# Four-layer preactivation megakernel: last stage's steps in a new order, Toeplitz blocks in four small buffers

## The chip, the cores and the metric

One Trainium2 chip, one NeuronCore of it. The metric is device time in microseconds from launch to end. Five engines work at once, each through its own queue in program order: TensorE (PE), VectorE (DVE), ScalarE (ACT), GpSimd (POOL) and SyncE (SP), which here only issues DMAs. They are ordered against each other by semaphores alone.

## The reference, cut to what matters

x is [256, 256, 7, 7] in float32: 256 images, 256 channels, 49 positions. Four residual layers follow one another, each on a group-normalised input; the first three stand here by what they do, since the change touches the second and the last two.

```python
x = x + L0(gn(x))   # 1x1 convolution with gathered weight rows
x = x + L1(gn(x))   # linear attention: qkv, depthwise 5x5 (w_dw), grouped pointwise, 16 heads, projection, batch norm
x = x + L2(gn(x))   # gate: for each of 32 channel groups, from the position with the largest channel sum
x = x + L3(gn(x))   # attention over positions, x + gamma * o

# L2, for one group v [8 channels, 49 positions]
idx = argmax(v.sum(0)); q = v[:, idx]; gap = v.mean(1)
sim = (q @ v) * D(idx) * zero + (gap @ v) * one       # D: two Gaussians of the distance to idx
ctx = (sim - mean(sim)) / (std(sim) + 1e-5) * weight + bias
out = x * sigmoid(ctx)

# L3
f, g, h = Wq @ x, Wk @ x, Wv @ x
beta = softmax(f.T @ g, over its first axis); out = gamma * (h @ beta) + x
```

## The kernel before

The work is cut into 16 chunks of 16 images, [128 channels, 2 halves, 784 columns]. After a short set-up (`setup_phase`) there are two stages.

**Stage two of the program, `layer_one_phase`**, does L0 and L1 in steps g: 16 passes of 8 steps on the first set of heads, then 16 passes on the second. Every engine has a function for one step (`pe_step`, `v_step`, `a_step`, `sp_step`). The depthwise 5x5 convolution is done as a matmul with a Toeplitz block of 49 x 49 for each channel. Its unit is a fill: six channels, `pe_fill` (L415 to L428), result in `p_dw`, copied out by ACT (`a_fill`, L694). There are 256 fills, 0 to 127 among the steps 68 to 122 and 128 to 255 among the steps 133 to 176. A fill needs two things in SBUF:

- `q2`, the inputs of four fills, which POOL gathers (`pool_gather`, L834) from `qd`; `qd` holds 16 fills, is single, and is loaded by SP in four DMAs (`sp_load_qd`, L824) at the third fill of the 16 before, that is at a fill F with F % 16 == 2;
- `tw`, the Toeplitz blocks, loaded by SP (`sp_load_tw`, L837 to L843): twice the same block for the two images of a pair, each as a DMA of 48 rows and one of 1 row, so four DMAs for a block.

A `tw` block holds `SB_FILLS` = 4 fills and there are two buffers. SP loads block F/4 + 1 when it comes to a fill F with F % 4 == 0, behind a wait for the fills before F (`dw_mm`). SP's queue also carries the stores and reloads of chunks, the loads of `agg_scratch` (L863) and the `qd` loads, all in program order; a wait of SP holds back all that is behind it.

**The last stage, `gate_and_attention_phase`**, does L2 and L3 in 21 rounds. Each engine has a function for one round (`v_round`, `pe_round`, `a_round`, `g_round`, `sp_round`), which is a list written out by hand: `run(v_prod, 2)` does the step `v_prod` for the chunk that entered 2 rounds ago. So five or six chunks are under way at once, and the order of a list, round after round, is the order of that engine's queue. No barrier stands between rounds. The steps that the prediction speaks of:

- DVE: `v_find` (argmax: `best`, `hot`, `last`), `v_hot` (`hot_exact`), `v_picked` and `v_qv` (the picked column), `v_prod` (`prod` = chunk x column, 1568 columns wide), `v_sim` (four small steps on `sim`), `v_max` (row maximum `smx` and its negative `neg_max`, for the softmax), `v_coef_rows`, `v_coef` (`coef`, `base`), `v_share` (`srec`, `share`), `v_zg` (gated and normalised chunk), `v_x4` (the result);
- POOL: `g_deviation` (`sstd`), `g_weighed`, `g_root` (`rstd`, and then a wait until DVE's `coef_rows` are written), `g_gapped` (1568 columns), `g_rest` twice (784), `g_probs` (`sc`, 784, behind DVE's `share`);
- PE: `pe_sim` (`p_stat<-prod`), whose result DVE's `sim` waits for, and the matmuls of the attention.

What orders `neg_max` against POOL in the kernel before and after is this wait:

```python
            done(g.tensor_tensor(rstd[:, :], var[:, :], W["minus_half"][:, 0:NQ], ALU.pow), "rstd_ok")
            wait(g, "coef_rows", 2 * it + 2)
```

Of the kernel before, what the change touches and what calls it, by code (L numbers as in the profile page):

```python
# [13 lines left out]
S = HW * HW  # L14
# [9 lines left out]
PR = 2 * S  # L24
# [167 lines left out]
def layer_one_phase(nc, bass, mybir, ins, W, dram, chunks):  # L192
# [8 lines left out]
    with ctx:  # L201
        def sb(name, shape):
            return ctx.enter_context(nc.sbuf_tensor(name, shape, f32))
# [4 lines left out]
        def sem(name):  # L208
            return ctx.enter_context(nc.semaphore(name))
# [6 lines left out]
        xb = sb("xb", [128, 2, KT, COLS])  # L216
        qd = sb("qd", [PR, NP // 2, QB_CH, 2])
        q2 = sb("q2", [PR, Q2, 2 * DB_CH, NP // 2, 2])
        tw = sb("tw", [PR, 2, 2, SB_CH, S])
        agg_out = sb("agg_out", [128, 2, DB_CH, PR])  # L220
        pwbd = sb("pwbd", [128, MT, 128])
        o = sb("o", [128, 2, 2, COLS])
# [37 lines left out]
        xb_st = [sem("xb_st0"), sem("xb_st1")]  # L260
        raw_st = [sem("raw_st0"), sem("raw_st1")]
        qd_in, q2_ok = sem("qd_in"), sem("q2_ok")
        tw_in = [sem("tw_in0"), sem("tw_in1")]
        agg_st = [sem("agg_st0"), sem("agg_st1")]
        ag_in = [sem("ag_in0"), sem("ag_in1")]
        pw_in, ones_ok, blank_ok = sem("pw_in"), sem("ones_ok"), sem("blank_ok")
# [9 lines left out]
        dw_mm, dw_ev = sem("dw_mm"), sem("dw_ev")  # L276
# [18 lines left out]
        FILLS = 3 * C // 6  # L295
# [120 lines left out]
        def pe_fill(pe, F):  # L416
            h, f = F // FILLS, F % FILLS
            U, SB = F // DB_FILLS, F // SB_FILLS
            if F % DB_FILLS == 0:
                pe.wait_ge(q2_ok, 2 * (U + 1))  # L420
            if F % SB_FILLS == 0:
                pe.wait_ge(tw_in[SB % 2], 64 * (SB // 2 + 1))
            wait(pe, dw_ev, F)
            for s in range(3):
                for cp in range(2):
                    mm = pe.matmul(p_dw[NP * cp:NP * cp + NP, PR * s:PR * s + PR], q2[:, U % Q2, DB_CH * cp + 3 * (f % DB_FILLS) + s, :, :].rearrange("r w q -> r (w q)"),  # L426
                                   tw[:, SB % 2, :, 6 * (F % SB_FILLS) + 2 * s + cp, :], start=True, stop=True)
# [408 lines left out]

        def sp_load_tw(sp, SB):  # L837
            sb_ = SB % (FILLS // SB_FILLS)
            wait(sp, dw_mm, SB_FILLS * (SB - 1))
            for i in range(2):  # L840
                for p0, p1 in ((0, S - 1), (S - 1, S)):
                    sp.dma_start(tw[S * i + p0:S * i + p1, SB % 2, i, :, :],
                                 ins["w_toep"][p0:p1, SB_CH * sb_:SB_CH * sb_ + SB_CH, :]).then_inc(tw_in[SB % 2], 16)  # L843

        def sp_load_agg(sp, c, m):

# [20 lines left out]
        def sp_step(sp, g):  # L867
            c, u = g // UN, g % UN
            if g % 4 == 0 and 4 <= g <= GA:
                sp_store_raw(sp, (g - 4) // UN, (g - 4) // 4 % 2)  # L870
            if u == 1 and 0 <= c - 2 < chunks:
                sp_store_part(sp, c - 2)
            if u == 5 and chunks <= c < NP2:
                sp_load_part(sp, c)
            if u == 2 and chunks <= c - 3 < NP2:
                sp_store_gate(sp, c - 3 - chunks)
            if u == 3 and 0 <= c and c + 2 < chunks:
                sp_load_x(sp, c + 2)
            if g == GA - 3:
                for m in range(MT):  # L880
                    sp_load_agg(sp, 0, m)
            if 1 <= u <= MT and 1 <= c - chunks + 1 < chunks:
                sp_load_agg(sp, c - chunks + 1, u - 1)
            for F in fills.get(g, ()):
                if F % SB_FILLS == 0 and F // SB_FILLS + 1 < 2 * FILLS // SB_FILLS and F > 0:
                    sp_load_tw(sp, F // SB_FILLS + 1)
                QB = F // QB_FILLS + 1
                if F % QB_FILLS == 2 and QB % (FILLS // QB_FILLS) > 0:
                    for part in range(QD_PARTS):
                        sp_load_qd(sp, QB, part)  # L890
# [50 lines left out]
def gate_and_attention_phase(nc, bass, mybir, W, z2_dram, out, ins, chunks):  # L941
# [11 lines left out]
    with ctx:  # L953
        def sb(name, shape, dt=f32):
            return ctx.enter_context(nc.sbuf_tensor(name, shape, dt))
# [4 lines left out]
        def sem(name):  # L960
            return ctx.enter_context(nc.semaphore(name))
# [316 lines left out]
        def v_round(v, at):  # L1278

            def run(step, age, *more):  # L1280
                if at[age] is not None:
                    step(v, at[age], *more)

            run(v_var, 3)
            run(v_picked, 2, 1)
            run(v_coef_rows, 3)
            run(v_max, 4)
            run(v_gate_r, 3)
            run(v_qv, 2)
# [8 lines left out]
            run(v_zg, 3, 1)
            run(v_dist, 1)
            run(v_context, 2)  # L1300
            run(v_picked, 1, 0)
            run(v_gate, 2)
            run(v_x4, 4, 0)
            run(v_find, 0)
            run(v_x4, 4, 1)
            run(v_g, 3)
            run(v_moment, 2)
# [114 lines left out]
        def pe_round(pe, at):  # L1422
            def run(step, age, *more):
                if at[age] is not None:
                    step(pe, at[age], *more)

            run(pe_turn, 4)
            run(pe_sums, 0)
            run(pe_hot, 1, 0)
            run(pe_out, 4, 0)  # L1430
            run(pe_out, 4, 1)
            run(pe_fg, 3)
            run(pe_hot, 1, 1)
            run(pe_hh, 3, 0)
            run(pe_scores, 3)
            run(pe_hh, 3, 1)
            run(pe_coef, 2)
            run(pe_hh, 3, 2)
            run(pe_gate, 2, 0)
            run(pe_hh, 3, 3)  # L1440
            run(pe_sim, 1)
            run(pe_gap, 0)
            run(pe_gate, 2, 1)
# [80 lines left out]
        def a_round(a, at):  # L1524
            def run(step, age, *more):
                if at[age] is not None:
                    step(a, at[age], *more)

            run(a_hh, 4, 0)
            run(a_rest, 4, 0)  # L1530
            run(a_rest, 4, 1)
            run(a_exp, 4, 0)
            run(a_hh, 4, 1)
            run(a_exp, 4, 1)
            run(a_rest, 4, 2)
            run(a_hh, 4, 2)
            run(a_square, 0)
            run(a_hh, 4, 3)
            run(a_sim_square, 2)
            run(a_gap, 1)  # L1540
            run(a_beta, 4)
            run(a_gauss, 1)
            run(a_tanh, 2)
            run(a_rest, 4, 3)
            run(a_sums, 0)
            run(a_gate2, 2)
            run(a_f, 3, 0)
            run(a_f, 3, 1)
# [47 lines left out]
        def g_round(g, at):  # L1596
            def run(step, age, *more):
                if at[age] is not None:
                    step(g, at[age], *more)

            run(g_deviation, 2)
            run(g_weighed, 2)
            run(g_root, 2)
            run(g_gapped, 0)
            run(g_rest, 3, 0)
            run(g_rest, 3, 1)
            run(g_probs, 3)
# [213 lines left out]
```

## Time and profile before

| | us |
|---|---|
| median of 3 runs | 2010.16 |
| lowest, highest | 2007.31, 2023.47 |
| profiled execution, its own time | 2015.16 |
| its span, first to last instruction | 2013.4 |
| PE, DVE, ACT, POOL busy in the span | 1721.6, 1293.5, 972.2, 290.5 |
| mean granted TensorE clock | 0.950 |

The profile is one execution. Times count from the start of the span. Busy time leaves out register, branch, semaphore and DMA-issuing instructions. An idle time in square brackets is what the engine waited just before an instruction, with what ended the wait; a wait for several semaphores is put down to the one that came last. The stage with the fills ends at about 1593 us, the last stage begins there.

### The profile page before, as it was taken

The numbers are of one execution on the slowest core, as the hardware profiler recorded it, in microseconds if no ns is written. First come the engines' busy times: TensorE is split into PE (matmuls) and PEld (weight loads), VectorE is DVE, ScalarE is ACT, GpSimd is POOL, SyncE is SP. The second block draws the span as 40 slices with busy tenths as digits, with TensorE's granted clock in tenths as the row PEclk, the third lists the DMA queues.
The fourth block names the chain that finished last, engine by engine and source line by source line (L and its number), as shares of the span: only waits on it lengthen the run. The fifth ranks groups of instructions, "written<-read, shape, count | busy, mean of one in ns | idle before, by whom it ended". The sixth has DMA issues, their size and how long they took to land. (4 is left out here: it accounts for less than half of the span.)

```text
span 2013.4 us, 43093 instructions
## 1 busy us (share of the span) xinstructions
PE 1721.6 (86%) x16396; PEld 1152.4 (57%) x16396; DVE 1293.5 (64%) x2887; ACT 972.2 (48%) x2581; POOL 290.5 (14%) x269
## 2 busy tenths in 40 slices
PE   2689999999999999998778788899988368888888
PEld 1355555555565555655556566666666246666666
DVE  4677777776455655534234434787787489999984
ACT  0354554554445444554333434554454146666666
POOL 1000000001111011101111111000000134444442
PEclk9899999999999999999888889999999679999989
DMA  3112222227676576458987897654461401122101
GB/s 104 41 65 81 81 81 88 98 100 192 195 207 178 156 215 193 150 162 215 243 202 213 215 261 215 170 150 127 127 161 49 154 1 66 65 71 85 56 33 49
DMA packets 200362, 267.51 MB, mean 133 GB/s; under 512 B 108696, under 2 KB 160032, under 8 KB 200160
## 3 DMA queue, kind: packets, MB, share of 16 engines
q1 hardware_dynamic: 189760, 225.95, 39.6%
q10 hardware_dynamic: 10240, 38.54, 6.3%
q8 instruction: 134, 2.20, 0.5%
q14 instruction: 68, 0.56, 0.1%
q0 software_dynamic: 160, 0.26, 0.0%
HBM read 149.11 MB, written 115.61 MB: 131 GB/s over the span
## 5 line engine op out<-in xcount | busy, mean ns | idle before, releaser
L499 DVE TENSOR_TENSOR vk<-p_vk,mask_vo 128x512 f32<-128x512 f32 x256 | 176.5, 689 | 471.0 <-PE p_vk L392 471.0
L426 PE MATMUL p_dw<-tw,q 98*64 98x98 f32 x3072 | 196.1, 264 | 93.3 <-ACT agg_out L694 38.6
L834 POOL COPY q<-qd 98x768 f32<-98x768 f32 x128 | 109.7, 895 | 1085.2 <-DMA qd<-qkv_scratch 786.1
L667 ACT ACTIVATE half_b<-p_qkv 98x384 f32<-98x384 f32 x256 | 134.2, 524 | 241.5 <-PE p_qkv L351 228.2
L426 PEld LDWEIGHTS p_dw<-tw,q 98*64 98x64 f32 x3072 | 146.1, 141 | 157.5 <-issue 61.1
L694 ACT ACTIVATE agg_out<-p_dw 128x294 f32<-128x294 f32 x256 | 106.9, 417 | 260.1 <-PE p_dw L426 243.1
L452 PE MATMUL p_g<-o,w_proj 128*128 128x392 f32 x512 | 207.1, 530 | 3.4 <-DVE var L555 2.9
L351 PE MATMUL p_qkv<-w_qkv,half_a 128*98 128x384 f32 x512 | 191.1, 497 | 6.7 <-DVE half_a L571 6.7
L351 PE MATMUL p_qkv<-w_qkv,z_odd 128*98 128x384 f32 x512 | 190.8, 496 | 1.8 <-DVE z_odd L571 1.8
L404 PE MATMUL p_out<-vk,qr 128*49 128x136 f32 x2048 | 171.1, 288 | 8.6 <-DVE oN L514 5.5
L711 ACT ACTIVATE o<-p_turn 128x196 f32<-128x196 f32 x256 | 85.4, 334 | 167.0 <-PE p_turn L413 165.8
L1400 PE MATMUL p_b<-wv,zg 128*98 128x256 f32 x512 | 125.0, 387 | 14.5 <-ACT hh L1514 11.3
L413 PE MATMUL p_turn<-ident,oN 128*128 128x128 f32 x512 | 111.9, 302 | 19.4 <-ACT qr L686 18.8
L404 PEld LDWEIGHTS p_out<-vk,qr 128*49 128x49 f32 x2048 | 110.6, 125 | 24.4 <-issue 10.0
L452 PEld LDWEIGHTS p_g<-o,w_proj 128*128 128x128 f32 x512 | 91.9, 200 | 56.3 <-issue 16.7
L673 ACT ACTIVATE vT<-half_b,image_of 98x256 f32<-98x256 f32 x256 | 124.1, 536 | 0.0
L392 PEld LDWEIGHTS p_vk<-vT,kT 98*32 98x32 f32 x4096 | 71.0, 109 | 88.5 <-issue 84.0
L392 PE MATMUL p_vk<-vT,kT 98*32 98x66 f32 x4096 | 113.0, 227 | 3.3 <-DVE vk L503 3.2
L514 DVE TENSOR_TENSOR oN<-p_out,rden 128x256 f32<-128x256 f32 x256 | 108.6, 424 | 8.8
L351 PEld LDWEIGHTS p_qkv<-w_qkv,half_a 128*98 128x98 f32 x512 | 80.1, 172 | 56.4 <-issue 45.9
L351 PEld LDWEIGHTS p_qkv<-w_qkv,z_odd 128*98 128x98 f32 x512 | 80.2, 172 | 51.3 <-issue 45.7
L673 ACT ACTIVATE vT<-p_qkv,image_of 98x256 f32<-98x256 f32 x256 | 106.9, 474 | 0.0
(212 smaller groups left out, 3112.9 us busy)
## 6 DMA issues: line engine op xcount, KB each, us to landing
qkv_scratch<-half_b SPq DMA_DIRECT2D x32, 1176.0 KB
qd<-qkv_scratch SPq DMA_DIRECT2D x64, 588.0 KB
agg_scratch<-agg_out ACTq DMA_DIRECT2D x128, 294.0 KB, 6.0
tw<-in_w_toep SPq DMA_DIRECT2D x128, 220.5 KB
half_a<-agg_scratch SPq DMA_DIRECT2D x48, 392.0 KB, 6.8
half_b<-agg_scratch SPq DMA_DIRECT2D x48, 392.0 KB, 6.9
half_a<-in_x SPq DMA_DIRECT2D x16, 784.0 KB, 4.6
x_scratch<-xb SPq DMA_DIRECT2D x16, 784.0 KB, 4.8
```

The costliest lines, as they stand in the source:

```text
L351: mm = pe.matmul(p_qkv[r][0:PR, 0:QKV], z[c % 2][:, t, PR * w:PR * w + PR], W["w_qkv"][:, t, QKV * e:QKV * e + QKV], start=(t == 0), stop= ...
L392: mm = pe.matmul(p_vk[32 * c:32 * c + 32, 2 * VC * pr:2 * VC * pr + 2 * VC], kT[:, G % 2, pr, 32 * c:32 * c + 32], vT[:, G % 2, pr, :, c, ...
L404: mm = pe.matmul(out_of[64 * i:64 * i + S, pr, 0:VO], qr[:, G % 4, at:at + S], vk[:, G % 2, pr, i, :], start=True, stop=True)
L413: mm = pe.transpose(turned_of[:, pr, 0:128], oN[:, G % 2, pr, :], W["ident"][:, :])
L426: mm = pe.matmul(p_dw[NP * cp:NP * cp + NP, PR * s:PR * s + PR], q2[:, U % Q2, DB_CH * cp + 3 * (f % DB_FILLS) + s, :, :].rearrange("r w q ...
L452: mm = pe.matmul(bank[:, 0:HALF], W["w_proj"][:, q0 + e, 128 * m:128 * m + 128], o[:, n % 2, e, HALF * h:HALF * h + HALF], start=(e == 0), ...
L499: v.tensor_tensor(dst[:, :, 0:128].rearrange("p k (c n) -> p k c n", c=HC), src[:, :, 0:2 * D].unsqueeze(2).to_broadcast([128, 4, HC, 2 * D]),
L514: v.tensor_tensor(oN[:, G % 2, :, :].rearrange("p r (h d) -> p r h d", h=8), out_of[:, :, 0:128].rearrange("p r (h d) -> p r h d", h=8), r ...
L667: a.activation(raw[:, e, g % 4, :, r], p_qkv[r][0:PR, 0:QKV], ACT.Copy).then_inc(raw_ev, 1)
L673: a.activation(vT[:, G % 2, :, i, :, 0:2 * D], src.rearrange("r q (c n) -> r q c n", c=HC), ACT.Copy, scale=W["image_of"][:, i:i + 1]).the ...
L834: g.tensor_copy(q2[:, U % Q2, DB_CH * cp:DB_CH * cp + DB_CH, :, :].rearrange("r n w q -> r w n q"), qd[:, :, at:at + DB_CH, :]).then_inc(q ...
L1400: mm = pe.matmul(p_b[0:PR, n % 2, C * q:C * q + C], two_images(zg[it % Z3S][:, t, :], 2 * n + q), wv[:, t, :], start=(t == 0), stop=(t == ...
```

## The change

It has two parts.

**The order of the last stage.** The lists of `v_round`, `pe_round`, `a_round` and `g_round` are written in a new order. Most ages go up by one, which alone moves nothing: the lists of after begin at another place of the cycle. What remains are moves within the round. On DVE, `dsum`, `hot` and `max` move ahead of `coef_rows`; `picked` of the second half, which stood between `var` and `coef_rows`, moves behind `gate_r`; `share` moves ahead of `prod`; `gate` moves behind `find`. On POOL, `probs` moves ahead of the two `rest`. On PE, the two `out` move ahead of `sums`, and `gap` ahead of `sim`. No step is added or taken away.

**The Toeplitz buffers.** `tw` has four buffers of two fills in place of two of four, the same bytes in SBUF. SP loads a block at each F with F % 2 == 0, for the fills F + 6 and F + 7, in place of F + 4 to F + 7 at each F with F % 4 == 0. A block's four DMAs move half as much; there are twice as many.

```diff
-QB_FILLS, SB_FILLS, DB_FILLS = 16, 4, 4
+QB_FILLS, SB_FILLS, DB_FILLS = 16, 2, 4
+TW_SLOTS = 4
...
-        tw = sb("tw", [PR, 2, 2, SB_CH, S])
+        tw = sb("tw", [PR, TW_SLOTS, 2, SB_CH, S])
...
-                pe.wait_ge(tw_in[SB % 2], 64 * (SB // 2 + 1))
+                pe.wait_ge(tw_in[SB % TW_SLOTS], 64 * (SB // TW_SLOTS + 1))
...
-            wait(sp, dw_mm, SB_FILLS * (SB - 1))
+            wait(sp, dw_mm, SB_FILLS * (SB + 1 - TW_SLOTS))
...
-                if F % SB_FILLS == 0 and F // SB_FILLS + 1 < 2 * FILLS // SB_FILLS and F > 0:
-                    sp_load_tw(sp, F // SB_FILLS + 1)
+                if F % SB_FILLS == 0 and F // SB_FILLS + TW_SLOTS - 1 < 2 * FILLS // SB_FILLS and F > 0:
+                    sp_load_tw(sp, F // SB_FILLS + TW_SLOTS - 1)
...
-            run(v_prod, 2)
-            run(v_share, 4)
+            run(v_share, 4)
+            run(v_prod, 2)
```

DVE's queue in a full round of the last stage, from `var` to the wide step behind it. Before:

```order
L1204 TENSOR_SCALAR var<-var 128x4
L1136 TENSOR_TENSOR pick<-z_3,p_rows 128x784
L1222 TENSOR_TENSOR std<-var,rstd 128x4
L1223 TENSOR_TENSOR rstd_of<-rstd,quarter 128x16
L1224 SCALAR_TENSOR_TENSOR coef_rows<-mean,rstd_of 128x16
L1226 SCALAR_TENSOR_TENSOR coef_rows<-std,quarter 128x16
L1256 TENSOR_REDUCE smx<-p_a 98x8
L1259 TENSOR_SCALAR neg_max<-smx 98x8
L1210 SCALAR_TENSOR_TENSOR gate_r<-gate,rstd 128x196
L1140 TENSOR_REDUCE qv<-pick 128x32
```

and after, where line numbers are higher by one:

```order
L1205 TENSOR_SCALAR var<-var 128x4
L1119 TENSOR_TENSOR hot_exact<-hot,last 128x196
L1257 TENSOR_REDUCE smx<-p_a 98x8
L1260 TENSOR_SCALAR neg_max<-smx 98x8
L1223 TENSOR_TENSOR std<-var,rstd 128x4
L1224 TENSOR_TENSOR rstd_of<-rstd,quarter 128x16
L1225 SCALAR_TENSOR_TENSOR coef_rows<-mean,rstd_of 128x16
L1227 SCALAR_TENSOR_TENSOR coef_rows<-std,quarter 128x16
L1211 SCALAR_TENSOR_TENSOR gate_r<-gate,rstd 128x196
L1137 TENSOR_TENSOR pick<-z_3,p_rows 128x784
```

`neg_max` stood behind the `coef_rows` for which POOL waits before it starts `gapped`; it now stands ahead of them.

Further on in the same round, from `base` on, DVE before:

```order
L1236 TENSOR_TENSOR base<-coef,gate_mean 128x32
L1146 TENSOR_TENSOR prod<-z_3,qv 128x1568
L1264 RECIPROCAL srec<-ssm 98x8
L1265 TENSOR_SCALAR share<-srec,gamma 98x8
L1151 TENSOR_TENSOR dsum<-gauss 128x196
L1252 TENSOR_TENSOR zg<-z_2,p_rows 128x784
L1162 SCALAR_TENSOR_TENSOR sim<-p_stat,half_zero,dsum 128x196
L1165 TENSOR_TENSOR sim<-sim,gap_sim 128x196
```

and DVE after:

```order
L1237 TENSOR_TENSOR base<-coef,gate_mean 128x32
L1265 RECIPROCAL srec<-ssm 98x8
L1266 TENSOR_SCALAR share<-srec,gamma 98x8
L1147 TENSOR_TENSOR prod<-z_3,qv 128x1568
L1253 TENSOR_TENSOR zg<-z_2,p_rows 128x784
L1163 SCALAR_TENSOR_TENSOR sim<-p_stat,half_zero,dsum 128x196
L1166 TENSOR_TENSOR sim<-sim,gap_sim 128x196
```

`share`, for which POOL's `sc` waits, now stands ahead of `prod`. POOL's queue after, in the same round (before, `sc` stood behind the two `rest`):

```order
L1572 TENSOR_TENSOR rstd<-var,minus_half 128x4
L1554 TENSOR_TENSOR gapped<-z_4,gate_gap 128x1568
L1593 TENSOR_TENSOR sc<-sc,share 98x784
L1586 TENSOR_TENSOR rest<-zg,coef 128x784
L1589 TENSOR_TENSOR rest<-rest,base 128x784
```

So the two `rest` now run behind `sc`, that is behind `prod` and not ahead of it.

SP's queue around a load of `qd` in the second half of the fills. Before (each pair of `tw` rows stands twice for a block, shown once):

```order
L863 DMA half_a<-agg_scratch 128x8x98
L824 DMA qd<-qkv_scratch 98x8x192 x4
L842 DMA tw<-in_w_toep 48x1176
L842 DMA tw<-in_w_toep 1x1176
L863 DMA half_a<-agg_scratch 128x8x98
```

and after:

```order
L843 DMA tw<-in_w_toep 48x588
L843 DMA tw<-in_w_toep 1x588
L825 DMA qd<-qkv_scratch 98x8x192 x4
L864 DMA half_b<-agg_scratch 128x8x98
L843 DMA tw<-in_w_toep 48x588
L843 DMA tw<-in_w_toep 1x588
L864 DMA half_b<-agg_scratch 128x8x98
```

The block for the ninth and tenth of 16 fills is now issued just ahead of `qd` and the one for the eleventh and twelfth behind it; before, the block for the ninth to twelfth stood behind it.

## Rows read from the trace of the kernel before

**Rows 1.** Busy time by stretch: us, PE, PEld, DVE, ACT, POOL, clock, DMA share, GB/s.
```profile
1700.00:1800.00 100.00, 87.59 (x814) 63.75 (x816) 93.97 (x189) 68.19 (x219) 46.37 (x35) 1.00 0.19 66
...
930.00:1260.00 330.00, 262.20 (x3303) 196.16 (x3301) 123.24 (x305) 129.86 (x363) 53.28 (x64) 0.90 0.89 227
```

**Rows 2.** POOL's timeline in the last stage: start us, us, what, idle before.
```profile
1648.22 1.01 POOL L1571 TENSOR_TENSOR rstd<-var,minus_half 128x4 f32<-128x4 f32 x1 [3.28 <-DVE var L1204]
...
1791.40 2.82 POOL L1553 TENSOR_TENSOR gapped<-z,gate_gap 128x1568 f32<-128x1568 f32 x1 [0.78 <-DVE coef_rows L1226]
1794.18 1.69 POOL L1585 TENSOR_TENSOR rest<-zg,coef 128x784 f32<-128x784 f32 x1
1795.95 1.50 POOL L1588 TENSOR_TENSOR rest<-rest,base 128x784 f32<-128x784 f32 x1
1799.66 1.54 POOL L1592 TENSOR_TENSOR sc<-sc,share 98x784 f32<-98x784 f32 x1 [2.21 <-DVE share L1265]
...
1931.07 1.01 POOL L1571 TENSOR_TENSOR rstd<-var,minus_half 128x4 f32<-128x4 f32 x1 [4.55 <-DVE var L1204]
...
2001.96 1.50 POOL L1592 TENSOR_TENSOR sc<-sc,share 98x784 f32<-98x784 f32 x1 [12.45 <-DVE share L1265]
```

**Rows 3.** Three DVE lines: duration in ns, least, median and longest.
```profile
L1259 DVE TENSOR_SCALAR neg_max<-smx x16: 172/2006/2009, 1650.8 to 1997.1; 98x8 f32<-98x8 f32 x16
L1236 DVE TENSOR_TENSOR base<-coef,gate_mean x16: 193/1107/1220, 1634.0 to 1981.6; 128x32 f32<-128x32 f32 x16
L1109 DVE TENSOR_TENSOR hot<-sums,best x16: 363/672/683, 1603.9 to 1926.1; 128x196 f32<-128x196 f32 x16
```

**Rows 4.** DVE's timeline in one full round of the last stage.
```profile
1792.24 2.00 DVE L1259 TENSOR_SCALAR neg_max<-smx 98x8 f32<-98x8 f32 x1
1794.16 0.35 DVE L1210 SCALAR_TENSOR_TENSOR gate_r<-gate,rstd 128x196 f32<-128x196 f32 x1
...
1797.42 1.78 DVE L1146 TENSOR_TENSOR prod<-z,qv 128x1568 f32<-128x1568 f32 x1
1799.12 0.19 DVE L1264 RECIPROCAL srec<-ssm 98x8 f32<-98x8 f32 x1
1799.35 0.23 DVE L1265 TENSOR_SCALAR share<-srec,gamma 98x8 f32<-98x8 f32 x1
1799.48 0.36 DVE L1151 TENSOR_TENSOR dsum<-gauss 128x196 f32<-128x196 f32 x1
...
1800.64 0.42 DVE L1162 SCALAR_TENSOR_TENSOR sim<-p_stat,half_zero,dsum 128x196 f32<-128x196 f32 x1
1801.09 0.36 DVE L1165 TENSOR_TENSOR sim<-sim,gap_sim 128x196 f32<-128x196 f32 x1
...
1801.88 0.36 DVE L1167 SCALAR_TENSOR_TENSOR sim<-ssum,sim 128x196 f32<-128x196 f32 x1
...
1802.68 0.36 DVE L1174 TENSOR_REDUCE ssq<-simsq 128x4 f32<-128x196 f32 x1 [0.16 <-ACT simsq L1468]
...
1806.91 0.97 DVE L1275 TENSOR_TENSOR x<-p_a,rest 128x784 f32<-128x784 f32 x1 [0.40 <-PE p_a L1417]
```

**Rows 5.** PE's timeline in the same round: the matmuls on `prod`.
```profile
1799.25 0.87 PE L1313 MATMUL p_stat<-prod,sel 128*32 128x196 f32 x16 [0.99 <-DVE prod L1146]
```

**Rows 6.** Who made PE wait from 930 to 1260 us: total, times, longest.
```profile
PE p_dw L426 <- DMA tw<-in_w_toep: 31.0, 5, 10.8
...
PE p_dw L426 <- POOL q L834: 15.7, 4, 6.8
```

**Rows 7.** SP's timeline around one load of `qd`.
```profile
1024.35 7.54 SPq L824 DMA_DIRECT2D qd<-qkv_scratch  x4
...
1035.12 5.73 SPq L842 DMA_DIRECT2D tw<-in_w_toep  x4
```

**Rows 8.** POOL's and PE's timeline behind it.
```profile
1043.57 3.18 POOL L834 COPY q<-qd 98x768 f32<-98x768 f32 x4 [19.24 <-DMA qd<-qkv_scratch]
...
1047.91 1.25 PE L426 MATMUL p_dw<-tw,q 98*64 98x98 f32 x12 [10.82 <-DMA tw<-in_w_toep]
```

More of the change, by code:

```diff
@@ L262, in layer_one_phase @@
         qd_in, q2_ok = sem("qd_in"), sem("q2_ok")
-        tw_in = [sem("tw_in0"), sem("tw_in1")]
+        tw_in = [sem(f"tw_in{i}") for i in range(TW_SLOTS)]
         agg_st = [sem("agg_st0"), sem("agg_st1")]
@@ L426, in pe_fill @@
                     mm = pe.matmul(p_dw[NP * cp:NP * cp + NP, PR * s:PR * s + PR], q2[:, U % Q2, DB_CH * cp + 3 * (f % DB_FILLS) + s, :, :].rearrange("r w q -> r (w q)"),
-                                   tw[:, SB % 2, :, 6 * (F % SB_FILLS) + 2 * s + cp, :], start=True, stop=True)
+                                   tw[:, SB % TW_SLOTS, :, 6 * (F % SB_FILLS) + 2 * s + cp, :], start=True, stop=True)
             mm.then_inc(dw_mm, 1)
@@ L838, in sp_load_tw @@
             sb_ = SB % (FILLS // SB_FILLS)
-            wait(sp, dw_mm, SB_FILLS * (SB - 1))
+            wait(sp, dw_mm, SB_FILLS * (SB + 1 - TW_SLOTS))
             for i in range(2):
                 for p0, p1 in ((0, S - 1), (S - 1, S)):
-                    sp.dma_start(tw[S * i + p0:S * i + p1, SB % 2, i, :, :],
-                                 ins["w_toep"][p0:p1, SB_CH * sb_:SB_CH * sb_ + SB_CH, :]).then_inc(tw_in[SB % 2], 16)
+                    sp.dma_start(tw[S * i + p0:S * i + p1, SB % TW_SLOTS, i, :, :],
+                                 ins["w_toep"][p0:p1, SB_CH * sb_:SB_CH * sb_ + SB_CH, :]).then_inc(tw_in[SB % TW_SLOTS], 16)
         def sp_load_agg(sp, c, m):
@@ L903, in _ @@
             sp.wait_ge(blank_ok, 1)
-            for SB in range(2):
+            for SB in range(TW_SLOTS):
                 sp_load_tw(sp, SB)
@@ L1282, in run @@
                     step(v, at[age], *more)
+            run(v_x4, 5, 0)
+            run(v_dist, 2)
+            run(v_context, 3)
+            run(v_x4, 5, 1)
+            run(v_find, 1)
+            run(v_gate, 3)
+            run(v_g, 4)
+            run(v_picked, 2, 0)
+            run(v_moment, 3)
+            run(v_dsum, 2)
             run(v_var, 3)
+            run(v_hot, 1)
+            run(v_max, 4)
+            run(v_coef_rows, 3)
+            run(v_gate_r, 3)
             run(v_picked, 2, 1)
-            run(v_coef_rows, 3)
-            run(v_max, 4)
-            run(v_gate_r, 3)
             run(v_qv, 2)
             run(v_coef, 3)
+            run(v_share, 4)
             run(v_prod, 2)
-            run(v_share, 4)
-            run(v_dsum, 2)
             run(v_zg, 3, 0)
             run(v_sim, 2)
-            run(v_hot, 1)
+            run(v_zg, 3, 1)
             run(v_ssq, 2)
[L1298 to L1307, printed above, removed]
         def pe_group_sum(pe, bank, src):
@@ L1425, in run @@
                     step(pe, at[age], *more)
[L1427 to L1443, printed above, removed]
+            run(pe_hh, 5, 1)
+            run(pe_hh, 5, 2)
+            run(pe_coef, 4)
+            run(pe_gate, 4, 0)
+            run(pe_hh, 5, 3)
+            run(pe_gap, 2)
+            run(pe_sim, 3)
+            run(pe_gate, 4, 1)
+            run(pe_turn, 5)
+            run(pe_out, 5, 0)
+            run(pe_out, 5, 1)
+            run(pe_sums, 1)
+            run(pe_hot, 2, 0)
+            run(pe_fg, 4)
+            run(pe_hh, 4, 0)
+            run(pe_scores, 4)
+            run(pe_hot, 2, 1)
         def a_sums(a, it):
@@ L1527, in run @@
                     step(a, at[age], *more)
[L1529 to L1548, printed above, removed]
+            run(a_rest, 5, 0)
+            run(a_rest, 5, 1)
+            run(a_hh, 5, 0)
+            run(a_exp, 5, 0)
+            run(a_exp, 5, 1)
+            run(a_hh, 5, 1)
+            run(a_hh, 5, 2)
+            run(a_rest, 5, 2)
+            run(a_square, 1)
+            run(a_hh, 5, 3)
+            run(a_beta, 5)
+            run(a_sim_square, 3)
+            run(a_rest, 5, 3)
+            run(a_gap, 2)
+            run(a_sums, 1)
+            run(a_tanh, 3)
+            run(a_gauss, 2)
+            run(a_f, 4, 0)
+            run(a_gate2, 3)
+            run(a_f, 4, 1)
         def g_gapped(g, it):
@@ L1599, in run @@
                     step(g, at[age], *more)
[L1601 to L1607, printed above, removed]
+            run(g_deviation, 3)
+            run(g_weighed, 3)
+            run(g_root, 3)
+            run(g_gapped, 1)
+            run(g_probs, 4)
+            run(g_rest, 4, 0)
+            run(g_rest, 4, 1)
         def sp_load(sp, it):
```

## The prediction, made before the changed kernel had run

> **What bounds the kernel now.** I read three views. First the busy time by stretch, for the two stretches that the change touches. In the last stage VectorE is busy 93.97 of 100 us, TensorE 87.59, at the full granted clock, and the DMA engines are at 0.19 [rows 1]: VectorE sets the pace, and TensorE is the next bound. From 930 to 1260 us, where the second half of the fills runs, TensorE is busy only 262.20 of 330 us, with the DMA engines at 0.89: there TensorE, which carries the work, waits for transfers.
>
> Next the period of the last stage. POOL's `rstd` comes once in a round: twelve rounds lie between 1648.22 and 1931.07 us [rows 2], 282.85 / 12 = 23.57 us each. VectorE's timeline of one such round shows what it is full of [rows 4]. Only two waits are named, 0.16 and 0.40 us. But three small instructions last far longer in the full rounds than at their shortest [rows 3]: `neg_max` 2.006 against 0.172, `base` 1.107 against 0.193, `hot` 0.672 against 0.363 us. That is 1.83 + 0.91 + 0.31 = 3.06 us of a round that is booked as busy and is a wait. For what, POOL's timeline tells: `neg_max` ends at 1794.24 and POOL's `gapped` at 1794.22 [rows 2, 4]. An instruction of VectorE that works from SBUF to SBUF (or reads two SBUF operands) stands still while POOL runs a wide one. It is let go a little before POOL's recorded end: 1794.24 - 0.17 = 1794.07, 0.15 us early. It works the other way too: the first `rest` lasts 1.69 us and the second 1.50, the first beside VectorE's `gate_r` [rows 2, 4]. Instructions that read PSUM, or reduce one operand, aren't held.
>
> So of a round's 23.57 us VectorE works 23.57 - 3.06 - 0.56 = 19.95.
>
> Last, who made TensorE wait among the fills: 31.0 us for `tw` and 15.7 us under POOL's name [rows 6], one of the latter at the very first fill of the half, which the change doesn't touch.
>
> **The order of the last stage, term by term.** No instruction is added, so the sum is over the stalls that go and come.
>
> *Gone.* `neg_max` now stands ahead of `coef_rows`, and POOL waits for those before it starts `gapped`: at that point POOL has nothing wide to run. -1.83. `gapped` then starts behind `gate_r` and lasts 2.82 us, beside `picked` (reads PSUM) and `qv` (one operand), and with 0.15 off its end it is over when `base` comes. -0.91. `find` stands ahead of `gate`, so POOL's `weighed`, which waits for `gate`, no longer runs beside `hot`. -0.31. The two named waits I take as gone, 0.56.
>
> *New.* `share` is now ahead of `prod`. POOL's `sc` waits for `share` and used to start 0.08 us after it ended (1799.66 against 1799.58), while VectorE starts its next instruction 0.13 us after `share`'s start [rows 4]. So `prod`, two SBUF operands and 1.78 us long, is first, and `sc` starts when it is over. Call the start of `prod` 0. The next VectorE instruction starts at 1.70 (1799.12 - 1797.42). `sc` then takes 1.50, its time undisturbed, in the last row of [rows 2], to 3.20, and the two `rest` follow at once, 1.50 each.
>
> VectorE meanwhile does the first `zg` (PSUM). TensorE's matmuls on `prod` end at 1800.12 [rows 5], 2.70 after its start; the first of the four `sim` steps reads them, so it starts at 2.74. Before, it came at 3.22 (1800.64 - 1797.42) and found them done; with `dsum` and `share` gone from between, it waits 0.12. The second `sim` step, two SBUF operands, would start 0.45 later, at 3.19, and the fourth 0.79 after that [rows 4]. `sc` has let go by 3.05 and the first `rest` is on since about 3.15. I take it that POOL is first: the second step waits until 3.15 + 1.50 - 0.15 = 4.50, that is 1.31. The second `rest` gets hold behind it, at about 4.8, and lets go at 6.15; the fourth step, due at 5.29, waits 0.86. Together 2.17. If VectorE were first at 3.19, the second step would lose nothing and the fourth 0.9: the bounds are 0.9 and 2.84 (below).
>
> The Trainium skill ("SBUF — State Buffer", section "SBUF: two separate sides") says that VectorE and GpSimd share one pair of ports under an exclusive lock, and whoever starts first holds it for the whole instruction. That `sc` has to stand behind `prod` is by that rule; the rows show POOL held only by the short `gate_r` (1.69 against 1.50). Were `sc` not held, it and the first `rest` would be done near 3.0, one `rest` alone would meet `sim`, and the round would come out at 19.95 + 0.12 + 1.26 = 21.3.
>
> *The round after:* 19.95 + 2.17 + 0.12 = 22.24 us, 1.33 less. TensorE's busy time is 0.8759 x 23.57 = 20.6 a round, so it doesn't take over, though little is left: what it does in a new order (`out` ahead of `sums`) could make `find` wait, which no row shows; the price lies between 0 and the 1.33 us won, and I take 0, since TensorE still has 1.6 us of idle in the round. Twelve full rounds: -16 us. Filling and draining I leave at 0, +-5.
>
> **The Toeplitz buffers.** The stall comes from one burst. SP issues the four `qd` loads from 1024.35 on and is held 7.54 us over them; the `tw` block behind, issued from 1035.12 to 1040.85, lands after `qd`: POOL, which waits for `qd`, starts at 1043.57, and TensorE, which waits for this block, at 1047.91, after 10.82 us of idle [rows 7, 8].
>
> How many fills does TensorE hold in hand when `qd` is issued? Call the first of 16 fills F. Before, `qd` goes out at F + 2, but SP's last wait is the one at F; blocks are issued up to fill F + 7: eight fills. After, there is a block at F + 2 as well, ahead of `qd` in SP's queue, with a wait for the fills before F + 2; blocks are issued up to F + 9, and TensorE stands at F + 2: again eight. The greater lead in fills (six in place of four) is eaten by the new wait, which holds back `qd` by two fills. What is left is that the block behind `qd` is half as large. From `qd`'s landing to this block's it took 1047.91 - 1043.57 = 4.3 us; half of it is 2.2. There are seven `qd` loads among these fills, so at most 7 x 2.2 = 15; not every group is as bad as this one (46.7 us over nine waits is 5.2 each, here 10.8), so I take 10. The bounds are 0 and 46.7, the whole of rows 6. `qd` two fills later costs nothing as far as the rows show: it landed at 1043.57, and its first use is eight fills behind the one that waited until 1047.91. Twice the DMAs: a typical issue is not on TensorE's path, and the packets carry the same bytes; if SP becomes late, that is a rival.
>
> **Sum.** -16 - 10 = -26 us. Made against the profiled execution, 2015.16 us (span 2013.4), that is 1989; the median is 2010.16, so the forecast is 1984.
>
> **Rivals.**
>
> *The `tw` waits vanish.* If blocks no longer stand behind `qd` long enough to matter, all of rows 6 goes: 46.7 + 16 = 63 less, 1947. For it: six fills of lead. Against it: eight fills in hand in both, and DMA engines at 0.89.
>
> *POOL keeps the port through `sc` and both `rest`.* Then the second `sim` step waits for the end of the second `rest`, 1.70 + 3 x 1.50 - 0.15 = 6.05 in place of 3.19: 2.86. The round is 22.9, -8 us in twelve. With no gain from `tw`, 2002. For it: POOL's instructions follow each other without a gap (`rest` starts at 1794.18, `gapped` ends at 1794.22). Against it: `gate_r` got in between these two.
>
> *SP becomes the bound among the fills.* This one ends slower. An issue of four `tw` DMAs took 5.73 us behind `qd` [rows 7]. If that price is by the DMA and not by the byte, twice as many issues in the burst put two more of 5.73 into SP's queue, and the blocks for later fills come late as well: 11.5 us for each of seven groups at the worst, 80 in all; it decides from 26 us on, so from 3.7 us a group. Taken at half, 40 more and 16 less: 2034. The skill's "DMA: Bandwidth & Descriptors" (section "Rules for kernel authors") speaks for this one: it says to gather small transfers into a large one, and that below 64 KB most of a transfer is overhead. The blocks of 48 rows stay above that, those of 1 row are far below in both.
>
> **How the numbers follow.** The forecast has 0.55, its own range 1972 to 1994; `tw` vanishing 0.14; the port kept 0.23; SP 0.08. A measurement of this kernel tells about 1% from no change, 20 us, so the line is at 1990: faster 0.14 + 0.46 = 0.60, same 0.23 + 0.09 = 0.32, slower 0.08. The range for 8 in 10 takes in the port rival and most of `tw` vanishing: 1952 to 2006.
>
> **What would show it.** In the profile after: `neg_max` near 0.17, `base` near 0.19, `hot` near 0.36 us; the second and fourth `sim` steps at 1.6 and 1.2 us in place of 0.36; POOL's `sc` booked at over 3 us; `rstd` every 22.2 us. Among the fills, waits for `tw` of some 30 to 40 us, now at the eleventh of 16 fills in place of the ninth. The prediction is wrong if `rstd` still comes every 23 us or more, if it comes every 21.5 or less, or if the waits among the fills are gone or have doubled.

## The result and the profile after

The changed kernel takes 1957.07 us (median of 4 runs, 1945.76 to 1959.89), the kernel before, on the same chip, 2008.74 us (median of 4, 2001.35 to 2023.47): a ratio of 0.9727, with an interval of 0.9698 to 0.9757. That is 52 us less, twice the 26 us of the forecast. It lies inside the range given for 8 in 10 (1952 to 2006), and outside the forecast's own (1972 to 1994). The profiled execution took 1959.19 us, its span 1957.4.

I compare the two traces in three stretches. All times here are of the profiled executions, 2013.4 against 1957.4 us of span, 56.0 less.

**The full rounds.** POOL's timeline after, in the last stage: the first and the last of 13 `rstd`, and one round in between (start us, us, what, idle before).

```profile
1623.55 1.06 POOL L1572 TENSOR_TENSOR rstd<-var,minus_half 128x4 f32<-128x4 f32 x1 [2.46 <-DVE var L1205]
...
1734.25 2.87 POOL L1554 TENSOR_TENSOR gapped<-z,gate_gap 128x1568 f32<-128x1568 f32 x1 [0.88 <-DVE coef_rows L1227]
1737.98 2.97 POOL L1593 TENSOR_TENSOR sc<-sc,share 98x784 f32<-98x784 f32 x1 [0.86 <-DVE share L1266]
1740.91 1.50 POOL L1586 TENSOR_TENSOR rest<-zg,coef 128x784 f32<-128x784 f32 x1
1742.48 1.50 POOL L1589 TENSOR_TENSOR rest<-rest,base 128x784 f32<-128x784 f32 x1
...
1884.60 1.06 POOL L1572 TENSOR_TENSOR rstd<-var,minus_half 128x4 f32<-128x4 f32 x1 [2.45 <-DVE var L1205]
```

Twelve rounds take 1884.60 - 1623.55 = 261.05 us, 21.75 each, against 282.85 us before [rows 2]: 21.8 us less. VectorE's timeline of the same round:

```profile
1733.42 0.17 DVE L1260 TENSOR_SCALAR neg_max<-smx 98x8 f32<-98x8 f32 x1
...
1737.33 0.19 DVE L1237 TENSOR_TENSOR base<-coef,gate_mean 128x32 f32<-128x32 f32 x1
...
1737.81 1.78 DVE L1147 TENSOR_TENSOR prod<-z,qv 128x1568 f32<-128x1568 f32 x1
...
1740.65 0.42 DVE L1163 SCALAR_TENSOR_TENSOR sim<-p_stat,half_zero,dsum 128x196 f32<-128x196 f32 x1 [0.18 <-issue]
1741.11 1.52 DVE L1166 TENSOR_TENSOR sim<-sim,gap_sim 128x196 f32<-128x196 f32 x1
1742.66 0.36 DVE L1167 TENSOR_REDUCE ssum<-sim 128x4 f32<-128x196 f32 x1
1743.05 1.15 DVE L1168 SCALAR_TENSOR_TENSOR sim<-ssum,sim 128x196 f32<-128x196 f32 x1
...
1748.93 0.36 DVE L1110 TENSOR_TENSOR hot<-sums,best 128x196 f32<-128x196 f32 x1
```

`neg_max`, `base` and `hot` are at their shortest [rows 3]. `sc` is booked from just behind `share` and lasts twice its work, since it stands behind `prod`; the second `sim` step ends at 1742.63, so with its own 0.36 us of work it was let go at 1742.27, 0.14 ahead of the recorded end of the first `rest` (1742.41); the fourth was let go at 1743.84, again 0.14 ahead of the end of the second. So what VectorE loses in a round went from 3.06 us of stalls and 0.56 of named waits to 1.16 + 0.79 of stalls and 0.18 of a wait, from 3.62 to 2.13 us. Who waits in the full rounds after, TensorE first, then VectorE (from 1645 to 1895 us; total, times, longest):

```profile
PE p_a L1418 <- ACT beta L1522: 3.7, 12, 0.3
...
DVE sim L1163 <- issue: 2.1, 12, 0.2
```

TensorE waits 0.31 us in a round (once in the twelve for `hh` as well, 0.3). It works the other 21.4.

**The drain.** From the last full `rstd` to the end of the span it is 72.8 us, before 82.3 (2013.4 - 1931.07): 9.5 less. 6.8 of them lie in the first draining round, from that `rstd` to the next: 27.00 us before (1958.06 - 1931.07), 20.20 after. In the kernel before TensorE's granted clock falls there, as this row of its stretches shows (us, then busy time of PE, PEld, DVE, ACT, POOL; clock, DMA share, GB/s):

```profile
1946.00:1958.00 12.00, 12.00 (x54) 8.72 (x53) 6.19 (x15) 3.82 (x11) 1.20 (x2) 0.57 0.16 67
```

Its mean of 0.57 says that the clock was at 1.2 GHz for most of these 12 us. In the kernel after it is at 1.00 in the same round:

```profile
1885.00:1905.00 20.00, 18.98 (x162) 13.88 (x161) 19.14 (x41) 13.42 (x47) 11.88 (x9) 1.00 0.10 40
```

**The fills.** The second half of the fills lasts from 942 to 1257 us before and from 938 to 1233 after. By the first `gapped` (1598.57 before, 1574.21 after) the last stage starts 24.4 us earlier, of which 20 come in this half. The stretches, before and after:

```profile
942.00:1257.00 315.00, 253.46 (x3191) 189.54 (x3190) 117.16 (x291) 125.70 (x350) 51.36 (x62) 0.90 0.88 226
```

```profile
938.00:1233.00 295.00, 248.28 (x3198) 185.94 (x3200) 117.12 (x292) 126.09 (x350) 52.19 (x62) 0.92 0.90 241
```

And who made TensorE wait there after:

```profile
PE p_dw L427 <- ACT agg_out L695: 22.2, 24, 2.8
PE p_dw L427 <- DMA tw<-in_w_toep: 20.0, 5, 6.2
PE p_dw L427 <- POOL q L835: 6.0, 1, 6.0
```

The waits for transfers fell from 46.7 us [rows 6] to 26.0. The 6.0 under POOL's name is the first fill of the half, which the change doesn't touch; the other three under POOL's name before stood behind a `qd` load like those for `tw`, and are gone. Of the 20.7 us, 5.0 came back as waits for ScalarE's copies of `p_dw` (17.2 us before, 22.2 after). TensorE is busy 5.2 us less for the same work, at a mean clock of 0.92 in place of 0.90. 20.7 - 5.0 + 5.2 = 20.9, less 1.1 us of a new wait that the view books on no engine, is the 20 us. The 24.4 us differ somewhat from one profile to the next: in four kernels with the old buffers (the kernel before and those of experiments 1, 3 and 7) the first `gapped` comes at 1593.3 to 1598.6 us, in four with the new ones (the kernel after and those of experiments 1, 2 and 4) at 1568.7 to 1577.7. The means lie 21.8 us apart.

The queue of SP around one `qd` load, after (SPq: time in SP's own DMA queue; x4: four DMAs):

```profile
1020.92 4.24 SPq L825 DMA_DIRECT2D qd<-qkv_scratch  x4
1025.21 2.62 SPq L864 DMA_DIRECT2D half_b<-agg_scratch  x1
1027.87 5.05 SPq L843 DMA_DIRECT2D tw<-in_w_toep  x4
```

This `qd` held SP for 4.24 us where it was 7.54 [rows 7]. Not every one did better: over the seven loads of the half it is 5.67 us in the mean against 6.85, and two of the seven (8.10 and 7.23) are longer than before (6.18 and 7.00). TensorE's wait for the block behind it, of 10.82 us [rows 8], became this one:

```profile
1039.08 1.25 PE L427 MATMUL p_dw<-tw,q 98*64 98x98 f32 x12 [2.98 <-DMA tw<-in_w_toep]
```

### The profile page after: what moved, and what is told of

It is laid out like the page before. It is cut to its first block and busy times, and to the rows that moved or that the text cites. A ratio compares the mean times of both kernels' runs of the same rounds, so it can differ in the third digit from the quotient of the medians.

```text
span 1957.4 us, 43415 instructions
## 1 busy us (share of the span) xinstructions
PE 1714.9 (88%) x16396; PEld 1143.8 (58%) x16396; DVE 1275.5 (65%) x2887; ACT 975.2 (50%) x2581; POOL 308.9 (16%) x269
## 5 line engine op out<-in xcount | busy, mean ns | idle before, releaser
L1554 POOL TENSOR_TENSOR gapped<-z,gate_gap 128x1568 f32<-128x1568 f32 x16 | 45.9, 2871 | 387.2 <-DMA z<-z_scratch 370.8
## 6 DMA issues: line engine op xcount, KB each, us to landing
qd<-qkv_scratch SPq DMA_DIRECT2D x64, 588.0 KB
tw<-in_w_toep SPq DMA_DIRECT2D x256, 110.2 KB
```

## The experiments

**1. Each part alone.** The theory: the parts lie in different stages, and their gains add up. The first kernel has the new order with the old Toeplitz buffers (the first line of its edit is below; the loads, waits and semaphores that name the slots go back with it), the second the old order with the new buffers (the same edit the other way, in the kernel before).

```diff
-QB_FILLS, SB_FILLS, DB_FILLS = 16, 2, 4
-TW_SLOTS = 4
+QB_FILLS, SB_FILLS, DB_FILLS = 16, 4, 4
```

> The new order of the last stage with the Toeplitz buffers of before. If the two parts act each in its own stage: rstd every 21.7 us as in the changed kernel (23.57 before), the first draining round without the long 27 us, last stage 31 to 32 us shorter; waits for tw named in all 46 us as before, at the ninth of 16 fills. Time about 31 less than before, ratio 0.983 to 0.987. If the parts help each other (say by the clock at the start of the last stage): less than 25.

> The small Toeplitz buffers with the order of before. Parts each in its own stage: the second half of the fills some 20 us shorter, tw waits of about 21 us at the eleventh of 16 fills; the last stage as before, rstd every 23.57 us, a first draining round of 27 us with TensorE at half clock. Time 20 to 24 less than before, ratio 0.987 to 0.990. If my prediction's term was right and the rest of the gain came from elsewhere: 10 less.

The order alone: 1979.43 us (1978.14 to 1982.87), ratio 0.9857 (0.984 to 0.9873). The buffers alone: 1988.82 us (1983.65 to 1994.77), ratio 0.9897 (0.9867 to 0.9927). The product is 0.9755, the change has 0.9727: the parts add up within the intervals. With the order alone the round is 21.76 us, the first draining round is at a clock of 1.00, and the drain takes 72.9 us; with the buffers alone the round is 23.57 us, the first draining round takes 1937.45 - 1910.65 = 26.8 us at a mean clock of 0.81, and the drain 82.4. So the drain's 9.5 us belong to the order. TensorE's waits for transfers, from 900 to 1260 us, with the order alone and then with the buffers alone:

```profile
PE p_dw L426 <- DMA tw<-in_w_toep: 26.0, 4, 10.5
PE p_dw L426 <- POOL q L834: 21.2, 5, 8.4
```

```profile
PE p_dw L427 <- DMA tw<-in_w_toep: 16.1, 5, 4.8
PE p_dw L427 <- POOL q L835: 6.6, 1, 6.6
```

47.2 us with the old buffers, 22.7 with the new ones, whatever the order of the stage behind.

**2. `neg_max` back behind `coef_rows`, in the kernel after.** If the stall at the port is what cost, it must come back.

```diff
-            run(v_max, 4)
             run(v_coef_rows, 3)
+            run(v_max, 4)
```

> The changed kernel with max put back behind coef_rows on VectorE. Port theory: gapped runs when neg_max comes, neg_max lasts 1.9 to 2.0 us again (0.17 in the changed kernel); also coef_rows stand directly behind hot and must wait 0.8 us for rstd. Round 21.74 + 1.7 + 0.8 = 24.2 us, 30 us slower in 12 rounds. Rival, that max ahead only gives TensorE its scores back earlier: neg_max stays at 0.17 and the round changes by less than 0.9.

Measured: 2027.01 us (2021.18 to 2038.52), ratio 1.0107 (1.0066 to 1.0149), so 70 us slower than the kernel after. The stall is back, and more: from the groups of VectorE, the waits of TensorE and VectorE (from 1645 to 1895 us), and the stretch from 1700 to 1800 us.

```profile
L1260 DVE TENSOR_SCALAR neg_max<-smx 98x8 f32<-98x8 f32 x10 | 20.0, 2004 | 0.3
```

```profile
PE p_rows L1322 <- DVE pick L1137: 21.0, 9, 2.3
...
DVE sim L1163 <- issue: 27.4, 9, 3.1
DVE x L1276 <- PE p_a L1418: 9.7, 9, 1.1
DVE std L1223 <- POOL rstd L1572: 9.0, 10, 0.9
```

```profile
1700.00:1800.00 100.00, 86.22 (x697) 61.12 (x695) 76.39 (x161) 57.50 (x179) 45.73 (x29) 0.86 0.14 49
```

`neg_max` lasts 2.00 us and `std` waits 0.90 for `rstd`, as expected. But VectorE is busy only 76.39 of 100 us: it waits for TensorE, which now waits 2.3 us in a round for `picked` and runs at a mean clock of 0.86. The round went from 21.75 to 27.3 us (ten rounds from 1671.39 to 1944.13). Two stalls of 1.83 and 0.90 us on VectorE cost 5.5. Seen from TensorE, which has no time left in the round: its waits went from 0.31 to 3.3 us a round (29.6 in nine, the 21.0 above and 8.6 for ScalarE), and its busy time from 21.4 to 24.0, at the lower clock. Together that is the 5.5. That the waits brought the clock down is argued from these rows, not tried. My expectation priced the two stalls alone.

**3. `neg_max` ahead, alone, in the kernel before.** The forecast put 1.83 us of its 3.06 on this one move.

```diff
-            run(v_coef_rows, 3)
             run(v_max, 4)
+            run(v_coef_rows, 3)
```

> The kernel before with one move, max ahead of coef_rows on VectorE. Port theory: neg_max falls to 0.17 us, but gapped and both rest run 1.2 us later, so base waits for the end of gapped and prod for the end of the first rest; 1.83 + 0.91 go, about 0.6 and 1.4 come, round near 22.8 us, 9 us less in 12 rounds. Rival, that neg_max alone costs: all of 1.83 a round is won, 22 us.

Measured: 2003.72 us (1995.99 to 2010.66, 10 runs), ratio 0.9971 (0.9949 to 0.9992): 5 us. The groups of VectorE from 1645 to 1910 us:

```profile
L1265 DVE TENSOR_SCALAR share<-srec,gamma 98x8 f32<-98x8 f32 x12 | 14.9, 1241 | 0.4
L1167 DVE SCALAR_TENSOR_TENSOR sim<-ssum,sim 128x196 f32<-128x196 f32 x12 | 13.7, 1145 | 0.4
L1236 DVE TENSOR_TENSOR base<-coef,gate_mean 128x32 f32<-128x32 f32 x12 | 10.2, 848 | 0.4
...
L1259 DVE TENSOR_SCALAR neg_max<-smx 98x8 f32<-98x8 f32 x12 | 2.1, 172 | 0.4
```

`neg_max` falls from 2.006 to 0.172 us, but `share` now lasts 1.24 in place of 0.23 [rows 4] and the fourth `sim` step 1.15 in place of 0.36. What held them, in POOL's timeline of one round:

```profile
1787.96 3.15 POOL L1585 TENSOR_TENSOR rest<-zg,coef 128x784 f32<-128x784 f32 x1
1791.19 1.57 POOL L1588 TENSOR_TENSOR rest<-rest,base 128x784 f32<-128x784 f32 x1
1792.72 1.64 POOL L1592 TENSOR_TENSOR sc<-sc,share 98x784 f32<-98x784 f32 x1
```

With `max` ahead, `coef_rows` and so `gapped` come later, and the first `rest` starts 5.50 us behind `rstd` in place of 4.56. There it stands behind `prod` (3.15 us in place of 1.69) and then holds `share`; `sc` holds the fourth `sim` step. -1.83 + 1.01 + 0.79 - 0.26 (`base`) = -0.29; another 0.19 is gone because the step behind the second `picked` starts 0.89 us after it and no longer 1.08. The round is 23.07 us, 0.50 less. The expectation had the size roughly (0.75 less), and one place wrong: `prod` wasn't held, `share` and `sim` were. One move alone shifts the stall; the change needs its moves together.

**4. Is TensorE the bound of the round now?** In the kernel after, POOL's first `rest` moves from behind `sc` to behind `weighed`, so that one `rest` less stands beside the `sim` steps.

```diff
             run(g_weighed, 3)
+            run(g_rest, 4, 0)
...
-            run(g_rest, 4, 0)
```

> The changed kernel with the first of POOL's two rest moved from behind sc to behind weighed, where VectorE reads PSUM. If the sim steps' waits for the port set the round: the fourth sim step goes from 1.15 back to 0.36 us, the second stays near 1.5, round 21.74 - 0.79 = 20.95 us, 10 us less in 12 rounds. Rival, TensorE has become the bound (it waits only 0.31 us a round): the sim step is short again but VectorE waits elsewhere, round 21.4 or more, 4 us less at most.

Measured: 1956.94 us (1952.84 to 1961.64), ratio 0.974 (0.9722 to 0.9758), the same as the kernel after. The fourth `sim` step is free (VectorE's timeline):

```profile
1745.76 0.36 DVE L1168 SCALAR_TENSOR_TENSOR sim<-ssum,sim 128x196 f32<-128x196 f32 x1
```

VectorE waits instead (from 1645 to 1895 us):

```profile
DVE best L1109 <- ACT sums L1450: 5.7, 11, 0.5
DVE sim L1163 <- issue: 2.0, 11, 0.2
DVE x L1276 <- PE p_a L1418: 1.9, 11, 0.2
```

It won 0.79 us a round and waits 0.7 more; TensorE waits 0.39 us in a round, and the round stays at 21.74. So VectorE's stalls at the port no longer set the pace in the kernel after: TensorE does.

**5. The burst behind the buffers.** Four `qd` DMAs of 588.0 KB go out at once. If the blocks behind them are late for that, sending one each at F % 16 = 2, 4, 6 and 8 must help, with the small buffers and with the old ones.

```diff
-                if F % QB_FILLS == 2 and QB % (FILLS // QB_FILLS) > 0:
-                    for part in range(QD_PARTS):
-                        sp_load_qd(sp, QB, part)
+                if F % QB_FILLS in (2, 4, 6, 8) and QB % (FILLS // QB_FILLS) > 0:
+                    sp_load_qd(sp, QB, F % QB_FILLS // 2 - 1)
```

The old buffers have no load at F + 2 and F + 6; the second kernel sends `qd` there all the same.

> The changed kernel with the four qd loads no longer issued together at the third of 16 fills but one each at the third, fifth, seventh and ninth, behind that fill's tw block. Burst theory: tw waits are blocks that stand behind 2.35 MB of qd in one queue; spread out, the waits for tw among the fills fall from some 20 us to under 5 and none for q takes their place; 15 to 25 us less than the changed kernel (clock included). Rival, the transfers are short of bandwidth as a whole (DMA engines 0.89 busy): the waits turn into waits for q at the first of 16 fills, time within 5 us.

> The new order of the last stage, the Toeplitz buffers of before (two of four fills), and the qd loads spread as in the run before. If the burst alone makes the waits, they are gone here too: within 5 us of that run. If the four small buffers are needed beside it: tw waits of 10 us or more stay.

With the small buffers: 1938.32 us (1930.55 to 1942.34), ratio 0.9653 (0.9618 to 0.9688), faster than the kernel after and the kernel before. With the old buffers and the new order: 1957.01 us (1952.58 to 1962.07), ratio 0.9739 (0.9713 to 0.9766), 22 less than the order alone. TensorE's waits from 900 to 1260 us with the small buffers, and the stretch from 930 on (before in [rows 1]):

```profile
PE p_dw L427 <- ACT agg_out L695: 25.9, 35, 3.3
PE p_dw L427 <- POOL q L835: 6.3, 1, 6.3
```

```profile
930.00:1260.00 330.00, 291.16 (x3739) 217.44 (x3740) 160.06 (x388) 152.05 (x424) 56.69 (x64) 0.95 0.93 246
```

No wait for `tw` is left, at a DMA share of 0.93. A single `qd` DMA now holds SP for 0.33 to 0.70 us. With the old buffers 8.0 us of `tw` waits are left. So the cause of the `tw` waits is shown: the burst. The buffers matter too, by 19 us also when the burst is gone (1957.01 against 1938.32). Of that, the `tw` waits are the smaller part: in its half of the fills TensorE waits 12.0 us less with the small buffers (32.2 against 44.2), and is busy 9.5 us less for the same fills, at a mean clock of 0.95 against 0.91.

**6. Lead or fills in hand?** The kernel after loads each block two fills later: a lead of four fills, as before, but with small blocks.

```diff
-                    sp_load_tw(sp, F // SB_FILLS + TW_SLOTS - 1)
+                    sp_load_tw(sp, F // SB_FILLS + TW_SLOTS - 2)
```

> The changed kernel with each tw block loaded two fills later (for F + 4 and F + 5, so three of the four buffers in use, and SP's wait two fills earlier). Hand theory of the prediction: what counts is the fills in hand when qd goes out, which are eight here too (the wait no longer holds qd back), so the waits stay near 20 us. Rival, that the lead in fills counts: they return to 40 us or more, 20 us slower than the changed kernel.

Measured: 1958.74 us (1953.15 to 1963.15), ratio 0.9749 (0.9719 to 0.9778), the same as the kernel after within the intervals (0.9698 to 0.9757). TensorE's waits for `tw` are 25.8 us in place of 20.0, those under POOL's name 8.4 in place of 6.0, those for `agg_out` 17.1 in place of 22.2. So two fills of lead are worth 8.2 us of waits for transfers, and most of that is spent on other waits: the gain in time is there without the lead.

**7. The clock in the drain.** In the kernel before, two unused sums stand in TensorE's queue in the first draining round, where a chunk's `sums` no longer come.

```diff
             run(pe_sums, 0)
+            if at[0] is None and at[1] is not None:
+                wait(pe, "gap_ev", chunks)
+                pe_group_sum(pe, p_sum[:, QC:2 * QC], sq)
+                pe_group_sum(pe, p_sum[:, QC:2 * QC], sq)
```

> The kernel before, old order and old Toeplitz buffers, with two channel-group sums (32 matmuls, results unused) in TensorE's queue at the place of the missing sums, in the first draining round alone. Theory (the granted clock falls in that round because TensorE idles 0.99 and 1.44 us close together, the second where no sums stand; the fall makes the round 27.0 us): the idle of 1.44 us ahead of the hot_exact matmuls is gone, the granted clock stays at 1.00 through this round and it lasts 20 to 22 us, so the program is 5 to 7 us faster (ratio 0.9965 to 0.9975) and the drain ends with what the change gained there. Rival (the fall comes from elsewhere, and the new order saves by its chain of steps): the clock falls all the same, the round stays at 26.5 to 27.5 us and the time is that of the kernel before or 1 us more. Everything ahead of 1931 us is the same in both.

TensorE's rows at this place in the kernel before:

```profile
1945.51 0.34 PE L1321 MATMUL p_rows<-hot_exact,spread_exact 64*128 64x196 bf16 x4 [1.44 <-DVE zg L1252]
1945.78 3.37 PE L1417 MATMUL p_a<-beta,hh 98*128 98x98 f32 x16
```

and with the two sums:

```profile
1941.80 1.53 PE L1313 MATMUL p_sum<-sq,sel 128*32 128x196 f32 x32 [0.39 <-ACT gap_sim L1459]
1943.26 0.34 PE L1321 MATMUL p_rows<-hot_exact,spread_exact 64*128 64x196 bf16 x4
1943.54 2.03 PE L1417 MATMUL p_a<-beta,hh 98*128 98x98 f32 x16
```

The idle of 1.44 us is down to 0.39, and the clock no longer falls: the 16 matmuls on `beta` take 2.03 us, 3.37 in the kernel before, and the round 23.1 in place of 27.0. The drain is 4.4 us shorter (2006.3 - 1928.40 = 77.9). But the time is 2008.94 us (2004.14 to 2019.38, 12 runs), ratio 0.9998 (0.9975 to 1.0022): a gain of 4.4 us would be 0.9978, near the lower end of this interval, which takes in no gain as well. So the profile shows the mechanism and the timing doesn't show the gain. Of the drain's 9.5 us, the idle and the clock behind it are about half, 4.4 us in this profile, from which the two sums take a little themselves. The rest comes with the order at full clock (20.2 us for that round in the kernel after, 23.1 here); which of its moves brings it wasn't tried.

## Why the prediction was right or wrong

The direction was right, and so was the mechanism at the port. What failed is the size of two terms, -16 for the rounds and -10 for the buffers, and the 0 for the drain.

- **Right in its mechanism: the port.** `neg_max` 0.17, `base` 0.19, `hot` 0.36, the second and fourth `sim` steps 1.52 and 1.15 (forecast 1.6 and 1.2), the first step's wait 0.18 (0.12). `sc` behind `prod` is 2.97 us (over 3). The Trainium skill's page "SBUF — State Buffer" (section "SBUF: two separate sides") has the shared pair as a lock held for the whole instruction; 2.97 for an `sc` of 1.50 alone [rows 2] agrees (`sstd` in the last section is a case in which it doesn't hold, and there the measurement decides). The rival that POOL keeps the port through both `rest` is out: the second `sim` step got in between them. (Its price is 6.05 - 3.19 = 2.86; the 2.84 given as the upper bound is a slip.)
- **Wrong in size: the term "twelve full rounds: -16".** It measured -21.8, a round of 21.75 and not 22.24. The new stalls were 2.13 and not 2.29. The other 0.33 is in VectorE's work, taken as 19.95 and measured as 21.75 - 2.13 = 19.62. In the trace the steps behind `moment`, `var`, the second `picked` and `hot_exact` start 0.08 to 0.13 us sooner than before, 0.41 together. I took the spacing from a step to the next as fixed; it depends on which step comes next.
- **Wrong: "it doesn't take over", of TensorE.** I set its busy time from one 100 us row at 20.6 a round and left 1.6 idle. Its waits in the kernel before, 28.2 us in eleven rounds, already leave 21.0 of 23.57. It is 21.4 (21.75 less its waits of 0.31), and experiment 4 shows that it sets the round now. It cost the forecast nothing here, since VectorE needs the same 21.7, but nothing more was to be had on VectorE.
- **Wrong: "filling and draining I leave at 0".** The fill is unchanged (from the first `gapped` to the first of the twelve rounds' `rstd` 49.3 us after, 49.65 before); the drain gave 9.5. A drain isn't the full round with parts missing: in the kernel before TensorE idled 1.44 us at the place of the missing `sums`, and the clock fell to a mean of 0.57 over the 12 us behind; filling that place brought 4.4 us back (experiment 7).
- **Wrong in size: the term "-10" for the Toeplitz buffers.** It measured -24.4 in this pair of profiles and about -20 in the times (experiment 1). What was right is the place (the waits are now at the eleventh of 16 fills), the burst as their cause (experiment 5), and that the gain needs no lead in fills (experiment 6). What failed is the price of "the block behind `qd` is half as large": half of 4.3 us a group, so 15, and cut to 10 on top. Without the first fill's 6.0 the waits went from 40.7 to 20.0, 3.0 us a group where I put 2.2 and then 1.4. I expected 30 to 40 us of them to stay. And the sum had no term for the clock: the same matmuls took 5.2 us less at the higher one. Why the waits halve, by the size of the block itself or by a queue that is less full when `qd` comes, the runs don't separate. The rival by which all `tw` waits vanish gave 1947 us, nearer to the 1957 measured than the forecast's 1984, but not by its mechanism: 20.0 us of them stayed. They went with the spread of `qd`.
- **The rival that SP becomes the bound** is out: twice the issues came with 20 us less. The Trainium skill's rule to gather small transfers ("DMA: Bandwidth & Descriptors", section "Rules for kernel authors") speaks against the half blocks. They went from 220.5 to 110.2 KB a DMA, still above its 64 KB, and won some 20 us; here the measurement decides.
- The sum: -21.8 - 9.5 - 24.4 = -55.7 of the 56.0 us between the spans. The forecast of -26 had two of three terms too small and one at nothing, all on the same side. That the time still fell inside the wide range is in part luck: the range was that wide for `tw` waits that vanish, and they didn't.

## What to carry to other kernels

A stall at the port that VectorE and GpSimd share isn't removed by moving the step that shows it: the wide instruction meets the next one. Move it beside steps that read PSUM or reduce one operand, and check the engine that is next in line for its own idle time, over the whole stage, before you price more of it. Where small loads wait behind a large one in a single queue, send its parts one by one between the small ones before you buy more lead.

## What the runs showed that I had not expected

- Stalls of 1.83 and 0.90 us on VectorE cost 5.5 us a round when TensorE had only 0.31 us idle: its granted clock went from 1.00 to 0.86 in the same stretch (experiment 2). In the kernel before the stall of 1.83 stood at clock 1.00 [rows 1].
- `share`, 98 x 8 elements with a per-partition scale, was held 1.0 us when it met POOL's `rest` (experiment 3). POOL's `sstd`, 128 x 4, didn't hold the step beside it in the kernel after: `below`, with two SBUF operands, took its usual 0.17 us in the midst of it. So not every GpSimd instruction holds the port to its end.

```profile
1745.43 1.02 POOL L1560 TENSOR_TENSOR sstd<-ssq,plus_half 128x4 f32<-128x4 f32 x1 [1.44 <-DVE ssq L1175]
```

```profile
1746.16 0.17 DVE L1125 TENSOR_TENSOR below<-last,row_ends 128x24 f32<-128x24 f32 x1
```

- With the burst spread the DMA engines carried 246 GB/s from 930 to 1260 us, where it was 227 before [rows 1] and 235 after.
